# Spreading four tiles' biases on TensorE, and another order for the slot rows, in a two-layer model on eight cores

### What does this kernel compute?

```python
x = x + 0.5 * ffn0(layernorm(x)); x = x + attn0(layernorm(x)); x = x + 0.5 * ffn0(layernorm(x))   # m0, la, m1
x = x + 0.5 * ffn1(layernorm(x)); x = x + attn1(layernorm(x)); x = x + 0.5 * ffn1(layernorm(x))   # f0, fa, f1

def ffn0(x):                                     # 16 experts of 64 slots, D = 128, F = 256
    x  = layernorm(x) * norm_g + norm_b
    se = (layernorm(slot_embeds) * slot_g + slot_b) * scale
    logits   = einsum('bnd,esd->bnes', x, se)
    dispatch = softmax(logits, axis=1)           # over tokens
    combine  = softmax(logits.reshape(b, n, -1)) # over slots
    slots = einsum('bnd,bnes->besd', x, dispatch)
    gate  = gelu(einsum('besd,edf->besf', slots, Wg) + bg)
    up    = einsum('besd,edf->besf', slots, Wu) + bu
    eout  = einsum('besf,efo->beso', gate * up, Wd) + bd
    return einsum('bns,bso->bno', combine, eout)
```

### What does the change do?

The biases of the last four gate/up tiles are no longer loaded repeated: 8 rows of 512 are loaded, TensorE spreads each over 64 partitions with a matmul whose weights are a broadcast column of the identity, and ScalarE (three tiles) and VectorE (one) copy the banks into the weight tile. The load of the norm rows moves from ScalarE's queue to SyncE's. The turned slot rows lie in four banks of two tiles, and ScalarE copies out all four pairs; the second half is turned between the logits of tiles 2 and 3. VectorE normalises its rows from mean and deviation directly. POOL's affine rows wait for VectorE's rows of the second half. Three groups of dummies go, two get shorter.

```diff
-SLOT_BANK = (2, 3)
+SLOT_BANK = (2, 3, 6, 7)
+SPREAD = 4
+SPREAD_BANK = (0, 6, 7, 1)
-WARM = {"start": 14, "landed": 5, "variance": 4, "turned": 3, "slots": 2, "m0": 3, ...
+WARM = {"start": 14, "variance": 2, "turned": 1, "m0": 3, ...
 # SyncE's loads
-            for t in range(ST):
+            for t in range(ST - SPREAD):
                 sp.dma_start(w_gate[:, t, :], ins["w_gate"][t])...
+                if t == 0:
+                    sp.dma_start(norm_rows[:], ins["norm_rows"]).then_inc(sem("ld_rows"), 16)
+            for t in range(ST - SPREAD, ST):
+                sp.dma_start(w_gate[:, t, 0:2 * GW], ins["w_last"][t - ST + SPREAD])...
 # POOL, affine_rows
                     pool.wait_ge(sem("ld_rows"), 16)
+                    pool.wait_ge(sem("slot_normV1"), len(rows_of(1, "V")))
 # TensorE
-                    mm = turn(ps[:, SLOT_BANK[h], half(j)], slot_rows[:, h * SH + j, :])
-                mm.then_inc(sem("slot_turned"), 1)
+                    mm = turn(ps[:, SLOT_BANK[2 * h + j // 2], half(j % 2)], slot_rows[:, h * SH + j, :])
+                    if j % 2:
+                        mm.then_inc(sem("slot_turned"), 1)
-                    keep_clock(0, WARM["start"])
-                    pe.wait_ge(sem("ld_first"), 16)
-                    keep_clock(0, WARM["landed"])
+                    keep_clock(2, WARM["start"])
+                    pe.wait_ge(sem("ld_first"), 32)
+                    for n in range(SPREAD):
+                        for e in range(2):
+                            row = 2 * n + e
+                            mm = pe.matmul(ps[e * SLOTS:e * SLOTS + SLOTS, SPREAD_BANK[n], :], ident[0:2 * SPREAD, row:row + 1].broadcast_to([2 * SPREAD, SLOTS]),
+                                           bias_rows[:], start=True, stop=True)
+                        mm.then_inc(sem("slot_turned"), 1)
                     pe.wait_ge(sem("m0_var"), PER)
-                    keep_clock(0, WARM["variance"])
+                    keep_clock(2, WARM["variance"])
                     turn_tokens(st, TURN_BANK[st])
                     turn_slot_rows(0)
-                    keep_clock(7, WARM["turned"])
+                    pe.wait_ge(sem("copies"), SPREAD)
+                    keep_clock(0, WARM["turned"])
...
-                        if k == 2:
-                            keep_clock(7, WARM["slots"])
-                            turn_slot_rows(1)
-                            keep_clock(7, WARM["turned"])
-                        pe.wait_ge(sem("slot_t"), k // 2 + 1)
+                        pe.wait_ge(sem("slot_t"), k + 1)
+                        if k == 1:
+                            pe.wait_ge(sem("slot_col"), 3)
...
+                        if st == "m0" and t == 3:
+                            turn_slot_rows(1)
 # ScalarE
-                    act.dma_start(norm_rows[:], ins["norm_rows"]).then_inc(sem("ld_rows"), 16)
+                    act.dma_start(bias_rows[:], ins["bias_rows"]).then_inc(sem("ld_first"), 16)
+                def spread_out(n):
+                    act.wait_ge(sem("slot_turned"), n + 1)
+                    act.copy(w_gate[:, ST - SPREAD + n, 2 * GW:], ps[:, SPREAD_BANK[n], :]).then_inc(sem("copies"), 1)
-                def slots_turned_out(h):
+                def slots_turned_out(k):
+                    act.wait_ge(sem("slot_turned"), SPREAD + k + 1)
+                    act.activation(slot_t[:, k * 256:k * 256 + 256], ps[:, SLOT_BANK[k], 0:256], ACT.Identity, ...
+                    spread_out(0)
+                    spread_out(1)
                     slot_norms(0)
+                    spread_out(2)
                     tokens_out(0)
                     act.wait_ge(sem("slot_col"), 2)
                     slots_turned_out(0)
+                    slots_turned_out(1)
                     slot_norms(1)
+                    slots_turned_out(2)
+                    slots_turned_out(3)
 # VectorE
-                dve.wait_ge(sem("slot_shift"), h + 1)
+                dve.wait_ge(sem("slot_rstd"), h + 1)
-                    dve.tensor_scalar(slot_rows[:, t, :], slot_rows[:, t, :], slot_r[:, 1, t:t + 1], slot_stat[:, t, 0:1], ALU.mult, ALU.add)\
+                    dve.tensor_scalar(slot_rows[:, t, :], slot_rows[:, t, :], slot_stat[:, t, 0:1], slot_r[:, 1, t:t + 1], ALU.subtract, ALU.mult)\
                     token_out(st, 1)
+                    spread_out(3)
                     slot_shift(1)
                     slot_norms(1)
-                    logit_maximum(st, 0)
-                    slots_turned_out(1)
-                    for k in range(1, BANKS_L):
+                    for k in range(BANKS_L):
                         logit_maximum(st, k)
```

More of the change, by code:

```diff
@@ L70 @@
 TURN_BANK = {"m0": (4, 5), "m1": (4, 5), "f0": (7, 5), "fa": (6, 7), "f1": (6, 7)}
-WARM = {"start": 14, "landed": 5, "variance": 4, "turned": 3, "slots": 2, "m0": 3, "la_features": 2, "la_kv": 2, "la_sums": 3, "m1": 10, "f0": 4, "fa_sums": 3, "fa": 8}
+WARM = {"start": 14, "variance": 2, "turned": 1, "m0": 3, "la_features": 2, "la_kv": 2, "la_sums": 3, "m1": 10, "f0": 4, "fa_sums": 3, "fa": 8}
 STAGES = ("m0", "la", "m1", "f0", "fa", "f1")
@@ L152, in build @@
         norm_rows = sb("norm_rows", [P, 2 * D])
+        bias_rows = sb("bias_rows", [2 * SPREAD, 2 * FE])
         half_power = sb("half_power", [P, ST // 2])
@@ L265, in _ @@
                     .then_inc(sem(f"ld_slots{h}"), 16)
-            for t in range(ST):
+            for t in range(ST - SPREAD):
                 sp.dma_start(w_gate[:, t, :], ins["w_gate"][t]).then_inc(sem(f"ld_gate{t}"), 16)
+                if t == 0:
+                    sp.dma_start(norm_rows[:], ins["norm_rows"]).then_inc(sem("ld_rows"), 16)
+            for t in range(ST - SPREAD, ST):
+                sp.dma_start(w_gate[:, t, 0:2 * GW], ins["w_last"][t - ST + SPREAD]).then_inc(sem(f"ld_gate{t}"), 16)
             for h in range(2):
@@ L428, in moe_tensor @@
                 pe.wait_ge(*reached(f"{st}_negmax_n", 1))
-                if st == "m0":
-                    pe.wait_ge(sem("ident_r"), 1)
                 for k in range(BANKS_L):
@@ L709, in moe_scalar @@
                     act.dma_start(first[:], ins["first"]).then_inc(sem("ld_first"), 16)
-                    act.dma_start(norm_rows[:], ins["norm_rows"]).then_inc(sem("ld_rows"), 16)
+                    act.dma_start(bias_rows[:], ins["bias_rows"]).then_inc(sem("ld_first"), 16)
                     act.preload_act_table(ACT.Exp)
-                    act.wait_ge(sem("ld_first"), 16)
-                    act.copy(ident_r[:], ident).then_inc(sem("ident_r"), 1)
+                    act.wait_ge(sem("ld_first"), 32)
+                    act.copy(ident_r[:], ident).then_inc(sem("copies"), 1)
                 def slot_norms(h):
@@ L720, in slot_norms @@
                             .then_inc(sem(f"slot_normA{h}"), 1)
-                def slots_turned_out(h):
-                    act.wait_ge(sem("slot_turned"), h + 1)
-                    act.activation(slot_t[:, h * 512:h * 512 + 512], ps[:, SLOT_BANK[h], :], ACT.Identity,
+                def spread_out(n):
[3 more added lines that the diff above has]
+                    act.wait_ge(sem("slot_turned"), SPREAD + k + 1)
+                    act.activation(slot_t[:, k * 256:k * 256 + 256], ps[:, SLOT_BANK[k], 0:256], ACT.Identity,
                                    bias=slot_col[:, 1:2], scale=slot_col[:, 0:1]).then_inc(sem("slot_t"), 1)
@@ L920, in first_moments @@
                 go = Steps("m0_moments")
-                dve.wait_ge(sem("ld_first"), 16)
+                dve.wait_ge(sem("ld_first"), 32)
                 for i in range(PER):
@@ L941, in slot_moments, with spread_out @@
                 dve.tensor_scalar(slot_r[:, 0, cut], slot_stat[:, cut, 1], LN_EPS, None, ALU.add).then_inc(sem("slot_var"), 1)
[L943 to L947, removed]
+            def spread_out(n):
+                dve.wait_ge(sem("slot_turned"), n + 1)
+                dve.tensor_copy(w_gate[:, ST - SPREAD + n, 2 * GW:], ps[:, SPREAD_BANK[n], :]).then_inc(sem("slot_col"), 1)
             def token_out(st, i):
@@ L967, in slot_shift @@
                 dve.wait_ge(sem("slot_rstd"), h + 1)
-                cut = slice(h * SH, h * SH + SH)
+                cut = slice(h * SH + ROWS_BY[h].count("V"), h * SH + SH)
                 dve.scalar_tensor_tensor(slot_stat[:, cut, 0], slot_stat[:, cut, 0], -1.0, slot_r[:, 1, cut], ALU.mult, ALU.mult)\
@@ L1261, in arrange @@
         "w_gate": np.concatenate([by_pair(np.concatenate([a["L0_ffn_Wg"], a["L0_ffn_Wu"]], 2)), by_slot(a["L0_ffn_bg"]), by_slot(a["L0_ffn_bu"])], 2),
+        "bias_rows": np.concatenate([a["L0_ffn_bg"], a["L0_ffn_bu"]], 1)[EXPERTS - 2 * SPREAD:],
         "w_down": np.concatenate([by_pair(a["L0_ffn_Wd"].reshape(EXPERTS, 2, P, D).transpose(0, 2, 1, 3).reshape(EXPERTS, P, 2 * D)),
@@ L1266, in arrange @@
     }
+    got["w_last"] = got["w_gate"][ST - SPREAD:, :, 0:2 * GW]
+    got["w_gate"] = got["w_gate"][0:ST - SPREAD]
```

### Where does the old version spend its time?

One profiled execution on the slowest core, in us unless ns is written; L12 is line 12 of the kernel. 1 busy time (PEld: TensorE's weight loads), 2 busy tenths in 40 slices (PEclk: granted clock), 3 DMA queues, 4 the chain that ended last, 5 costly groups with the idle time before them and its releaser, 6 DMA issues.

```text
span 130.4 us, 2227 instructions; the slowest of 8 cores (128.7 to 130.4 us)
## 1 busy us (share of the span) xinstructions
PE 118.3 (91%) x829; PEld 83.6 (64%) x829; DVE 78.9 (61%) x218; ACT 72.3 (55%) x168; POOL 15.8 (12%) x28
## 2 busy tenths in 40 slices
PE   6968999999998799699999999899997989979992
PEld 2316688533986554579733899389983657468992
DVE  0187778299625665389689825664525896648321
ACT  3025496855550415788695770178682548158960
POOL 0068000000001402700000001230005000200000
PEclk9999999999999999999999999999999999999999
DMA  3999999999999800059700000000000000000001
GB/s 86 222 299 326 330 313 335 360 315 367 318 349 330 290 28 0 0 188 302 319 0 0 0 5 0 5 0 5 0 3 0 0 5 0 5 5 0 0 0 40
DMA packets 2748, 16.79 MB, mean 129 GB/s; under 512 B 304, under 2 KB 816, under 8 KB 2096
## 3 DMA queue, kind: packets, MB, share of 16 engines
q1 hardware_dynamic: 2160, 13.60, 32.2%
q0 software_dynamic: 144, 2.62, 5.7%
q10 hardware_dynamic: 432, 0.40, 1.0%
HBM read 16.49 MB, written 0.13 MB: 127 GB/s over the span
## 4 chain that ended last, share of the span: by engine, by line
PE 66%; DVE 13%; ACT 9%; DMA 4%; POOL 3%; issue 3%; POOLq 0%; DVEq 0%; ACTq 0%
PE ps L569 13%; PE ps L447 11%; PE ps L341 9%; PE ps L475 6%; PE ps L413 5%; PE ps L487 5%; DMA gate_up<-in_slot_embeds 4%; PE ps L389 3%; ACT gate_up L693 3%; PE ps L609 3%; PE ps L595 3%; ACT silu_out L823 2%; PE ps L433 1%; DVE slot_stat L933 1%; PE ps L347 1%
## 5 line engine op out<-in xcount | busy, mean ns | idle before, releaser
L347 PE MATMUL ps<-zeros 128*128 128x512 bf16 x66 | 18.5, 414 | 2.0 <-DVE zeros L986 1.2
L447 PE MATMUL ps<-w_gate,slots_t 128*64 128x512 f32 x64 | 14.2, 595 | 0.0
L1026 DVE SCALAR_TENSOR_TENSOR gate_up<-ps,rz_s,w_gate 128x512 f32<-128x512 f32 x16 | 11.6, 746 | 3.8 <-PE ps L447 3.5
L569 PE MATMUL ps<-act_hi,ffw_hi 128*128 128x256 f32 x64 | 12.3, 293 | 0.6 <-ACT act_hi L827 0.6
L347 PEld LDWEIGHTS ps<-zeros 128*128 128x128 bf16 x66 | 6.5, 105 | 9.4 <-issue 2.7
L569 PE MATMUL ps<-act_lo,ffw_hi 128*128 128x256 f32 x64 | 11.0, 279 | 0.0
L341 PE MATMUL ps<-first,gate_up 128*128 128x128 f32 x72 | 10.5, 277 | 0.3 <-ACT gate_up L693 0.2
L1132 DVE TENSOR_TENSOR act_lo<-act_whole,act_hi 128x256 fp32r<-128x256 f32 x16 | 6.8, 423 | 6.3 <-ACT act_whole L842 5.6
L569 PEld LDWEIGHTS ps<-act_hi,ffw_hi 128*128 128x128 f32 x64 | 9.5, 188 | 1.6 <-ACT act_hi L827 1.0
L341 PEld LDWEIGHTS ps<-first,gate_up 128*128 128x128 f32 x72 | 8.2, 141 | 3.3 <-DVE gate_up L1033 1.6
L447 PEld LDWEIGHTS ps<-w_gate,slots_t 128*64 128x64 f32 x64 | 4.4, 137 | 8.3 <-issue 8.0
(11 more groups left out here) (174 smaller groups left out, 211.6 us busy)
## 6 DMA issues: line engine op xcount, KB each, us to landing
w_gate<-in_w_gate SPq DMA_DIRECT2D x8, 768.0 KB, 15.8
ffw<-in_ffw SPq DMA_DIRECT2D x1, 2816.0 KB, 36.7
w_down<-in_w_down SPq DMA_DIRECT2D x2, 1280.0 KB, 26.3
ffw_hi<-in_ffw POOLq DMA_DIRECT2D x1, 2560.0 KB, 11.3
late<-in_late SPq DMA_DIRECT2D x1, 1186.0 KB, 30.9
gate_up<-in_slot_embeds SPq DMA_DIRECT2D x2, 256.0 KB, 6.2
first<-in_first ACTq DMA_DIRECT2D x1, 194.5 KB, 5.5
norm_rows<-in_norm_rows ACTq DMA_DIRECT2D x1, 128.0 KB, 7.4
```

The source lines that it names most:

```text
L347: pe.matmul(ps[:, bank, :], zeros[:, 0:P], zeros[:], start=True, stop=True, skip_group_check=True)
L447: mm = pe.matmul(ps[e * SLOTS:e * SLOTS + SLOTS, GATE_BANK[t % len(GATE_BANK)], :], slots_t[:, t * P + e * SLOTS:t * P + e * SLOTS + SLOTS ...
L569: return pe.matmul(ps[:, 4 * layer + o, 0:SEQ], w[:, at:at + P], view(part[:, layer, k, :]), start=k == 0 and part is act_hi, stop=k == HK ...
L1026: dve.scalar_tensor_tensor(gate_up[:, t, :], ps[:, GATE_BANK[t % len(GATE_BANK)], :], rz_s[:, t:t + 1], w_gate[:, t, 2 * GW:], ALU.mult, A ...
```

### How fast was the old version?

| what | value |
|---|---|
| median of three runs (lowest, highest) | 132.82 us (132.65, 133.34) |
| the profiled execution, its time | 132.19 us |
| its span on the slowest core (all cores) | 130.4 us (128.7 to 130.4) |
| busy: PE, DVE, ACT, POOL | 118.3, 78.9, 72.3, 15.8 us |
| loaded and stored by this core | 16.79 MB |
| granted TensorE clock, mean of each core | 0.999 to 1.000 |

### What was expected?

The slot-row chain up to ScalarE's last exponential of the first mixture (about 19.36 us) was taken as the bound. Gaps of 1.39 us removed less a 0.3 us later start net 1.1 us: 131.7 us, 130.8 to 132.9 (8 in 10).

### Faster or slower?

Run time went up by 2.1%.

| what | before | after |
|---|---|---|
| time: median (range) of four runs before; two runs after | 132.78 us (132.65 to 133.34) | 135.5 and 135.9 us |
| ratio to the kernel before | 1 | 1.0212, 95% interval 1.0178 to 1.0247 |
| span of the slowest core (all cores) | 130.4 us (128.7 to 130.4) | 133.4 us (128.9 to 133.4) |
| granted TensorE clock, mean of each core | 0.999 to 1.000 | 0.973 to 1.000 |
| moved by one core | 16.79 MB | 15.76 MB |

The account below looks back on a forecast made before the run.

Parts of the forecast that it names:

- Four tiles take 3.55 us.: Bias spreading on TensorE ahead of the tokens: four gate/up tiles at 0.89 us each, from eight tiles in 7.09 us.
- The rival: half the clock in the spread, about 135.3 us.: TensorE's spread at half clock takes 7.1 us, pushing tokens 3.6 us further back, less 1.1; chance of slower 0.17.
- The spread begins at 6.3 to 6.9 us.: Spread on TensorE can begin once first inputs and small bias rows have landed, and ends at 9.9 to 10.4 us.
- The new order gains 1.1 us.: First mixture's exponentials on ScalarE: start at 14.4 instead of 14.09 us, but gaps of 1.09 and 0.30 us go.
- Loading 1 MB less is worth nothing, as no wait in this stage ends on it.: Loads: 1 MB less ends earlier, but no wait in this stage ends on it, so nothing was credited.

### Why was the prediction wrong?

The forecast was 131.7 us (130.8 to 132.9), 0.8% faster; measured were 135.5 and 135.9 us, 2.1% slower. **The main cause is TensorE's clock.** The eight matmuls that spread the biases use 8 of the array's 128 rows; within them, or shortly behind, the granted clock of six of the eight cores fell from 2.4 to 1.2 GHz and stayed there until 15 to 17 us on the trace of the profiled run, with TensorE busy for 0.97 or more of every microsecond meanwhile. With the same matmuls widened to 128 rows of mostly zeros, and hardly anything else altered (24 rows of zeros more to load, two clears on VectorE and a wait for them), the clock held on every core and the kernel took 132.42 us, a ratio of 1.000 to the kernel before (0.9961 to 1.0040).

On the slowest core the gate/up matmuls began 3.0 us later than before the change. That is 1.4 us of later landing of the inputs, less 1.3 us that the new order gains, plus 2.9 us for the clock.

- *"Four tiles take 3.55 us."* This is the step that failed: the spread was priced at the full clock, and the forecast's sum had nothing for a clock that falls. The price was that of the gate/up tiles, which have the same 512 columns but contract over 128 rows; it held where the clock did (3.65 us), and was 5.39 us on the slowest core. The half clock also lasted beyond the spread, into the dummies, the turns and the first logits. From the landing of the last input to the gate/up matmuls took 19.56 us, against 16.67 with the spread over 128 rows: 2.9 us, of which 1.7 fell within the spread and 1.2 behind it.
- *The rival: half the clock in the spread, about 135.3 us.* It named the mechanism and came within 0.6 us, but on other terms, so that the nearness of its number is in part luck: it doubled the whole spread and nothing else (7.1 us), while the fall came midway and lasted into the logits, and the later landing was not in it. It was argued from the first dummies of the kernel, which take 0.43 us each against 0.23 for later ones, not from the 8 rows, and the chance of slower was put at 0.17.
- *The spread begins at 6.3 to 6.9 us.* Too early for the cores that count: on the two slowest cores it began at 7.65 and 7.71 us, on the other six at 6.13 to 6.92. Before, the last core's tokens and identity landed at 6.27 us; in the five kernels that also waited for the bias rows it was 7.1 to 7.7, and in one that did not load them 6.70. Loading the bias rows first did not help (132.77 us). Why the pair lands late is open.
- *The new order gains 1.1 us.* Right in size: with the clock held, the time from landing to gate/up fell from 17.98 to 16.67 us, 1.3 us with the spread included, and the gaps between the exponentials went. The later landing, 1.2 us in that kernel, took it back; hence a ratio of 1.000 and not a gain.
- *Loading 1 MB less is worth nothing, as no wait in this stage ends on it.* True of the trace before, where the down weights had landed at about 31.8 us (issued at 6.9, 24.9 us on the way), 0.8 us ahead of their first matmul at 32.60; not true once gate/up begins earlier. With the new order but the repeated biases still loaded, and no spread, TensorE waited up to 2.7 us for those weights, two cores fell to half clock behind the wait, and the kernel took 134.28 us (1.0127). Part of that loss has another source: on six of its cores TensorE stood still for another 1.1 to 2.4 us at 80 to 83 us, as it does not in the kernel before, for a reason that the profile does not show. With 1 MB less (spread over 128 rows) the weights landed at about 29.0 us on the slowest core. What the smaller load is worth by itself, no run shows.

The Trainium skill's page "TensorE: Matmul & The Clock Gate", section "What's actually happening", says that a monitor gates the clock between these two levels by how busy TensorE has been. The section "HAM oscillation — how this bites in real kernels" puts the fall down to idle gaps, such as a wait for a load. The kernel with the new order and no spread has falls of that kind: 2.42 and 2.66 us of waiting for the down weights on two cores, then half clock (a standstill of 2.38 us on a third left the clock full). The changed kernel does not agree. Cores 0, 5 and 7 were busy in every microsecond from 2 us on (1.00 of each), and their clock fell between 8 and 10 us. The slowest core did wait 0.94 us just ahead of its spread, but with the spread over 128 rows the slowest core waited 1.36 us in the same place and kept its clock. Here the measurement decides: work on few rows did not hold the clock as the same work on all rows did.

Open: why cores 2 and 6 kept the clock through the same eight-row matmuls. Their first fourteen dummies took less time (5.03 and 4.99 us instead of 5.18 to 5.83 on the five that fell in the spread), but core 4, with 4.90 us, fell at 11 to 12 us. With the spread alone put into the kernel before, the one core that kept the clock had 4.60 us, and one with 5.04 fell. No run varied this alone.

### What carries over to other kernels?

A matmul put in for TensorE to do a copying job had two prices here, its columns and what it did to the clock. If the operands of such a matmul fill only a few rows, try padding them to the full height with zeros: it took no longer here (3.65 us either way at full clock) and was worth 2.1% of the kernel. Look at the granted clock of every core in the stretch that a change touches, for a busy share of 1.00 hides half speed. Before crediting a stage that becomes faster, see how early the next stage's loads land: 0.8 us of slack was all that the down weights had.

### What did the runs show of the hardware?

- Eight-row f32 matmuls of 512 columns, two side by side on 64 columns each, ran with TensorE busy throughout, and the clock fell to half in or after them on 6 of 8 cores (7 of 8 with the spread alone put into the kernel before); the same matmuls over 128 rows, 120 of them zeros, held it through the first mixture on 8 of 8, in three traces.
- A pair of loads of 194.5 KB and 64 KB on one queue, the small one first, landed at 6.8 to 7.7 us on all cores, while two loads of 256 KB on another queue, issued at the same time, had their first half in use by 4.3 us.
